# Attention over four images: the last exponentials split by queries, one query projection and the output products moved to other steps, the range check on ScalarE

## The diff under test

- `extra`: the projection of the second half of an image's queries (`qk`, piece 3) moves from the image before to step 0 of the image itself; the y products of the image before move from steps 0 and 8 to steps 6 and 14, and to 8 and 11 in the last image; the other projections shift. Their copies, statistics and the multiplications before them move along. The number of extra turns stays 38.
- Last step: the exponentials are made for all four heads by halves of the queries (two of 4 x 256 columns) in place of one head and three heads; the sums take the last step last, one piece after the other.
- In the last image, the inversion of slice 6's sums comes one step earlier.
- Range check: the first seven slices' sums are compared on GpSimd as before; the last slice's are compared by signs on ScalarE, straight from the last sums. The count runs before the last y product and the flag is written before the last copy of y; VectorE reads it while GpSimd makes the root.
- The last slice is scaled on VectorE, and its addition and store go in two halves.

```diff
 BN_EPS = 1e-5
 BANK = 512
-QK_FIRST = (7, 8, 10, 11)
-QK_LATER = (2, 3, 4, 5)
+QK_FIRST = (7, 8, 10)
+QK_LATER = (3, 4, 5)
 V_FIRST = (12, 13)
-V_LATER = (10, 11)
+V_LATER = (8, 10)
+Y_LATER = (6, 14)
+Y_LAST = (8, 11)
 PIECES = 2
 WARM = 10
...
         o_last = sb("o_last", [P, BANK])
         rec_last = sb("rec_last", [P, BANK])
-        in_range = sb("in_range", [P, 3, B * NH * SC])
-        bad = sb("bad", [1, B * NH * SC + 1])
+        EARLY = (B * NH - 1) * SC
+        CHECKS = EARLY + 2 * PIECES
+        within = sb("within", [P, 2, EARLY])
+        in_range = sb("in_range", [P, CHECKS])
+        signs = sb("signs", [P, 2, BANK // PIECES])
+        sign_sums = sb("sign_sums", [P, 2 * PIECES])
+        bounds = sb("bounds", [P, 3])
+        bad = sb("bad", [1, CHECKS + 1])
         with_max = sb("with_max", [1, 1], I32)
         row = sb("row", [P, 4])
...
             return QK_FIRST if b == 0 else QK_LATER
+        def y_steps(b):
+            return Y_LAST if b == B - 1 else Y_LATER
         def v_steps(b):
...
                  4: ("first", 0, 5, qk_by_act, 3),
                  STEPS + 13: ("means", 2, 0, means_taken, 3),
-                 2 * STEPS + 6: ("means", 2, 1, means_taken, 4)}
+                 2 * STEPS + 7: ("means", 2, 1, means_taken, 4)}
         for b in range(B):
             f = b * NH
             if b:
-                extra[b * STEPS] = ("y", b - 1, 0, y_ready, f - 1)
+                extra[b * STEPS] = ("qk", b, 3, qk_by_act, 3 + b * 4)
                 extra[b * STEPS + 1] = ("sums", b - 1, 1, sums_taken, f)
-                extra[b * STEPS + MC] = ("y", b - 1, 1, y_ready, f)
+                for n, g in enumerate(y_steps(b)):
+                    extra[b * STEPS + g] = ("y", b - 1, n, y_ready, f - 1 + n)
             extra[b * STEPS + MC + 1] = ("sums", b, 0, sums_taken, f + 1)
             if b < B - 1:
...
             parts = [range(i, j) for i, j in zip(cuts, cuts[1:])]
             groups[s] = [(part[0], [(at + h) % BANKS for h in part]) for part in parts]
-            for j, part in enumerate(parts):
-                freed += [(exp_done, exps[s] + j + 1)] * len(part)
+            if s < B * STEPS - 1:
+                for j, part in enumerate(parts):
+                    freed += [(exp_done, exps[s] + j + 1)] * len(part)
+            else:
+                at_last = [(at + h) % BANKS for h in range(HEADS)]
+                runs = sorted({0, HEADS} | {h for h in range(1, HEADS) if at_last[h] == 0})
+                parts = [range(i, j) for _ in range(PIECES) for i, j in zip(runs, runs[1:])]
+                freed += [(exp_done, exps[s] + len(parts))] * HEADS
             exps.append(exps[s] + len(parts))
             if s and s - 1 in extra:
...
             freed.append(None)
+        def exps_of_piece(i):
+            runs = exps[B * STEPS] - exps[B * STEPS - 1]
+            return exps[B * STEPS - 1] + (i + 1) * runs // PIECES
         def home(*what):
...
         LAST_SUMS = [home("last", 0, i)[:, 0:BANK // PIECES] for i in range(PIECES)]
+        STORES = [(f, slice(0, BANK)) for f in range(last_f)]
+        STORES += [(last_f, slice(i * BANK // 2, (i + 1) * BANK // 2)) for i in range(2)]
+        def of_x(f, cols):
+            b, n = divmod(f, NH)
+            return x_sb[:, 0, b, n * BANK + cols.start:n * BANK + cols.stop]
         @block.sync
...
                         wait(sp, skip_done, b + 1)
                         sp.dma_start(out_d[b, 1], x_sb[:, 1, b]).then_inc(out_sent, DMA)
-            turn_sums(B * NH - 1)
-            for f in range(B * NH):
+            for i, (f, cols) in enumerate(STORES):
                 b, n = divmod(f, NH)
-                sp.wait_ge(res_ready, f + 1)
-                sp.dma_start(out_d[b, 0][:, n * BANK:(n + 1) * BANK], y_sb[:, f, :]).then_inc(out_sent, DMA)
-            sp.wait_ge(out_sent, (B + B * NH) * DMA)
+                sp.wait_ge(res_ready, i + 1)
+                sp.dma_start(out_d[b, 0][:, n * BANK + cols.start:n * BANK + cols.stop], y_sb[:, f, cols])\
+                    .then_inc(out_sent, DMA)
+            sp.wait_ge(out_sent, (B + len(STORES)) * DMA)
         @block.gpsimd
...
             nc.gpsimd.tensor_tensor(centre[:], ident[:], group_avg[:], ALU.subtract).then_inc(const_made, 1)
+            for value, col in ((-LEAST, 0), (MOST, 1), (0.5 - BANK // PIECES, 2)):
+                nc.gpsimd.memset(bounds[:, col:col + 1], value).then_inc(bounds_made, 1)
             def reciprocal_roots(i):
...
             pool.wait_ge(rec_done, last_f)
-            pool.wait_ge(sums_in, B * NH * DMA)
-            nc.gpsimd.tensor_copy(sums_all[:, last_f], sums_c[:, last_f % NH]).then_inc(range_parts, 1)
-            pool.wait_ge(range_parts, 1)
             flat = sums_all[:].rearrange("p f e -> p (f e)")
-            nc.gpsimd.tensor_scalar(in_range[:, 0], flat, LEAST, None, ALU.is_ge).then_inc(range_parts, 1)
-            nc.gpsimd.tensor_scalar(in_range[:, 1], flat, MOST, None, ALU.is_le).then_inc(range_parts, 1)
-            pool.wait_ge(range_parts, 3)
-            nc.gpsimd.tensor_tensor(in_range[:, 2], in_range[:, 0], in_range[:, 1], ALU.mult).then_inc(range_known, 1)
+            nc.gpsimd.tensor_scalar(within[:, 0], flat, LEAST, None, ALU.is_ge).then_inc(range_parts, 1)
+            nc.gpsimd.tensor_scalar(within[:, 1], flat, MOST, None, ALU.is_le).then_inc(range_parts, 1)
+            pool.wait_ge(range_parts, 2)
+            nc.gpsimd.tensor_tensor(in_range[:, 0:EARLY], within[:, 0], within[:, 1], ALU.mult).then_inc(range_known, 1)
             def bn_root(times):
...
                     else:
                         wait(act, sums_done, image * NH + n + 1)
+                if s == B * STEPS - 1:
+                    for cols in LAST_COLS:
+                        for i, j in zip(runs, runs[1:]):
+                            nc.scalar.activation(probs[:, s % RING, i:j, cols],
+                                                 banks[:, at_last[i]:at_last[j - 1] + 1, cols], ACT.Exp,
+                                                 scale=SCALE).then_inc(exp_done, 1)
+                    return
                 for h, at in groups[s]:
                     nc.scalar.activation(probs[:, s % RING, h:h + len(at)], banks[:, at[0]:at[-1] + 1], ACT.Exp,
...
                     if b == 1 and g == 14:
                         take_means(2, 0)
-                    if b == 2 and g == 7:
+                    if b == 2 and g == 8:
                         take_means(2, 1)
                     if b and g == 1:
                         take_o(f - 1)
-                        take_y(f - 2)
+                        take_qk(b, 3)
+                    if b and g - 1 in y_steps(b):
+                        take_y(f - 2 + y_steps(b).index(g - 1))
                     if b and g == 2:
                         take_sums(f - 1)
                     if g == MC + 1:
                         take_o(f)
-                        if b:
-                            take_y(f - 1)
                     if g == MC + 2:
                         take_sums(f)
...
-            wait(act, sums_in, last_f * DMA)
+            act.wait_ge(bounds_made, 3)
+            def signs_of(i):
+                for j, scale in enumerate((1.0, -1.0)):
+                    made = nc.scalar.activation(signs[:, j], LAST_SUMS[i], ACT.Sign, bias=bounds[:, j:j + 1], scale=scale,
+                                                accum_out=sign_sums[:, 2 * i + j:2 * i + j + 1])
+                return made
             act.wait_ge(last_sums, 2)
-            nc.scalar.copy(sums[:, LAST_COLS[1]], LAST_SUMS[1]).then_inc(last_sums_second, 1)
+            signs_of(1).then_inc(signs_made, 1)
             act.wait_ge(last_rec, 1)
-            nc.scalar.copy(sums[:, LAST_COLS[0]], LAST_SUMS[0]).then_inc(sums_taken, 1)
-            act.wait_ge(last_sums_second, 1)
+            act.wait_ge(signs_made, 1)
+            signs_of(0).then_inc(signs_made, 1)
+            act.wait_ge(signs_made, 2)
+            nc.scalar.activation(in_range[:, EARLY:], sign_sums[:], ACT.Sign, bias=bounds[:, 2:3]).then_inc(range_last, 1)
             take_y(last_f - 1)
+            act.wait_ge(count_done, 1)
+            nc.scalar.activation(bad[:, 0:CHECKS], home("count", 0, 0)[0:1, 0:CHECKS], ACT.Sign, bias=1.0,
+                                 scale=-1.0 / P, accum_out=bad[:, CHECKS:]).then_inc(bad_known, 1)
+            act.wait_ge(bad_known, 1)
+            nc.scalar.activation(with_max[:], bad[:, CHECKS:], ACT.Sign).then_inc(flag_ready, 1)
             act.wait_ge(stats_taken, 1)
             nc.scalar.copy(y_sb[:, last_f, :], home("y", B - 1, 1)).then_inc(y_ready, 1)
-            act.wait_ge(count_done, 1)
-            nc.scalar.activation(bad[:, 0:B * NH * SC], home("count", 0, 0)[0:1, 0:B * NH * SC], ACT.Sign, bias=1.0,
-                                 scale=-1.0 / P, accum_out=bad[:, B * NH * SC:]).then_inc(bad_known, 1)
-            act.wait_ge(bad_known, 1)
```

(72 more changed lines are left out.)

## The program it belongs to

```python
g = _gn(x)
qkv = jnp.einsum('oc,bcn->bon', w_qkv, g[:, :128].reshape(B, 128, N)).reshape(B, 3, 4, 32, N)
q, k, v = (qkv[:, 0], qkv[:, 1], qkv[:, 2])
attn = jax.nn.softmax(jnp.einsum('bhdn,bhdm->bhnm', q, k) * 32 ** -0.5, axis=-1)
out = jnp.einsum('bhnm,bhdm->bhdn', attn, v).reshape(B, 128, N)
out = jnp.einsum('oc,bcn->bon', w_proj, out)
mean = out.mean(axis=(0, 2), keepdims=True)
var = out.var(axis=(0, 2), keepdims=True)
out = (out - mean) * jax.lax.rsqrt(var + BN_EPS) * gamma[None, :, None] + beta[None, :, None]
return x + jnp.concatenate([out.reshape(B, 128, H, W), g[:, 128:]], axis=1)
```

## The kernel as it stood

| what | value |
|---|---|
| median of 3 runs | 196.09 us (195.71 to 196.27) |
| profiled execution's own time | 195.59 us |
| its span | 193.9 us |
| PE, DVE, ACT busy | 177.4, 167.3, 155.7 us |
| PE busy, 20 to 50 us; 61 to 100 us | 30.00 of 30.00; 39.00 of 39.00 us |
| PE busy, 140 to 152 us; 152 to 170 us | 11.34 of 12.00; 17.16 of 18.00 us |
| last exponentials end | 175.19 us |
| o_n of slice 6 (waited 1.76 us for the reciprocals) | 175.89, 0.69 us |
| statistics of slice 6 | 180.48, 0.69 us |
| flag of the range check written | 183.40, 0.20 us |
| last batch factor ready | 184.31 us |
| last additions; last store issued | 185.71, 5.64 us; 191.4 us |

### One profiled run, no edit

The page is one execution under the profiler, slowest core; times in us unless marked ns, Lnnn a source line. Parts: engine busy times, 40 slices in busy tenths (PEclk is TensorE's granted clock), DMA queues, the critical chain, the costliest instruction groups (busy, mean ns, idle before and its releaser), DMA issues.

```text
span 193.9 us, 5104 instructions
## 1 busy us (share of the span) xinstructions
PE 177.4 (92%) x2172; PEld 51.0 (26%) x2172; DVE 167.3 (86%) x172; ACT 155.7 (80%) x211; POOL 9.0 (5%) x21
## 2 busy tenths in 40 slices
PE   7899999999999999999999999999999989999300
PEld 7734322223322221242222222241121112123100
DVE  2579999879999999597899986899998979997774
ACT  2158889989899898988898988989988997993383
POOL 4100050000000000000000002000000000000400
PEclk9999999999999999999999999999999999999965
DMA  5891000000100010000100010000300012015037
GB/s 158 303 411 54 0 0 3 0 5 13 50 0 5 0 30 29 0 5 5 54 3 2 2 57 0 5 5 28 136 3 2 7 54 112 2 45 231 2 138 300
DMA packets 7155, 10.95 MB, mean 56 GB/s; under 512 B 2780, under 2 KB 3804, under 8 KB 7132
## 3 DMA queue, kind: packets, MB, share of 16 engines
q1 hardware_dynamic: 6412, 10.28, 14.6%
q10 hardware_dynamic: 720, 0.33, 0.7%
HBM read 6.29 MB, written 4.25 MB: 54 GB/s over the span
## 4 chain that ended last, share of the span: by engine, by line
PE 60%; DVE 17%; DMA 10%; issue 7%; ACT 3%; POOL 1%; ACTq 0%; SPq 0%; DVEq 0%; POOLq 0%
PE banks L652 24%; PE banks L668 21%; DVE acc L920 8%; PE banks L587 5%; DMA rec<-rec_d 5%; DVE y_sb L1065 3%; PE banks L612 2%; DMA rec_d<-rec_c 2%; PE banks L679 2%; PE banks L599 2%; PE banks L622 2%; ACT probs L457 2%; DMA x_sb<-in_x 2%; DVE x_sb L894 1%; DVE y_stats L939 1%
## 5 line engine op out<-in xcount | busy, mean ns | idle before, releaser
L457 ACT ACTIVATE probs<-banks 128x1024 f32<-128x1024 f32 (+2 forms) x148 | 125.4, 908 | 18.6 <-PE banks L652 16.6
L920 DVE TENSOR_TENSOR acc<-acc,probs 128x2048 f32<-128x2048 f32 x46 | 105.1, 2285 | 5.8 <-ACT probs L457 5.2
L652 PE MATMUL banks<-qk 32*64 32x512 f32 x1024 | 71.3, 612 | 0.0
L668 PE MATMUL banks<-probs,v_T 128*32 128x512 f32 x512 | 67.7, 604 | 0.0
L652 PEld LDWEIGHTS banks<-qk 32*64 32x64 f32 x1024 | 15.0, 129 | 45.2 <-ACT probs L457 34.9
L668 PEld LDWEIGHTS banks<-probs,v_T 128*32 128x32 f32 x512 | 10.4, 108 | 50.9 <-ACT probs L457 28.4
L920 DVE TENSOR_TENSOR acc<-probs 128x2048 f32<-128x2048 f32 x8 | 18.3, 2284 | 4.2 <-ACT probs L457 4.2
L587 PE MATMUL banks<-xn,w_T 128*32 128x512 f32 x96 | 12.5, 592 | 0.0
L368 POOL TENSOR_TENSOR r<-g_var,half 128x1 f32<-128x1 f32 (+2 forms) x3 | 4.5, 1488 | 112.9 <-DVE g_var L867 112.9
L813 DVE BATCH_NORM_STATS2 stats<-x_sb 128x6 f32<-128x512 f32 x14 | 9.0, 684 | 0.0
L622 PE MATMUL banks<-o_n,w_T 128*32 128x512 f32 x56 | 7.3, 595 | 1.5 <-DVE o_n L934 1.5
(11 more groups left out here) (83 smaller groups left out, 77.4 us busy)
## 6 DMA issues: line engine op xcount, KB each, us to landing
x_sb<-in_x SPq DMA_DIRECT2D x7, 512.0 KB, 6.3
out<-x_sb SPq DMA_DIRECT2D x4, 512.0 KB, 2.7
out<-y_sb SPq DMA_DIRECT2D x8, 256.0 KB, 2.1
rec<-rec_d SPq DMA_DIRECT2D x7, 256.0 KB
x_sb<-in_x ACTq DMA_DIRECT2D x2, 128.0 KB, 3.2
x_sb<-in_x SPq DMA_DIRECT2D x2, 128.0 KB, 3.0
w_rows<-in_L_conv_w_qkv SPq DMA_DIRECT2D x1, 192.0 KB, 3.3
sums_c<-sums SPq DMA_DIRECT2D x8, 8.0 KB
```

The costliest lines, as they stand in the source:

```text
L457: nc.scalar.activation(probs[:, s % RING, h:h + len(at)], banks[:, at[0]:at[-1] + 1], ACT.Exp, scale=SCALE).then_inc(exp_done, 1)
L652: made = nc.tensor.matmul(banks[wide, into[h]], qk[rows, b % 2, 1, keys], qk[rows, b % 2, 0, n * BANK:(n + 1) * BANK], start=True, stop=True)
L668: made = nc.tensor.matmul(ps_o[rows], v_T[:, b % 2, m, rows], probs[:, s % RING, h], start=(m == 0), stop=(m == MC - 1))
L920: nc.vector.tensor_tensor(acc[:, n], old, probs[:, s % RING], ALU.add).then_inc(add_done, 1)
```

## Forecast, written ahead of the run

Bounds: TensorE and ScalarE exchanging score banks inside the images, where stalls can be won, and the tail's path through the last products. 1.7 + 0.45 + 0.4 + 0.1 = 2.65 us, taken as 2.5: 193.6 us, range 192.4 to 195.2.

## Measured

Run time went down by 1.5%.

Four runs of the changed kernel have a median of 193.28 us (193.16 to 193.71), four of the kernel before 196.03 us (195.71 to 196.27): ratio 0.9854, 95% interval 0.9808 to 0.9900, so 2.75 us and 1.5% faster. The profiled execution took 193.71 us, its span is 191.9 us against 193.9 us.

A forecast was written before the change was run, and what follows sets the result against it.

The forecast's parts named there:

- The steps: Last image: TensorE's two waits for o_n go once the moved products find it ready, 0.86 plus 0.8, together 1.7 us.
- the place given to the second: Second wait for o_n, 0.8 us, placed at step 56 of the last image, behind the multiplication in step 7.
- To the last statistics: Tail: split last exponentials and earlier inversion let the last statistics start at about 180.95, not 181.41, 0.45 us.
- Scaling behind the flag: Tail: the flag comes about 2.5 us earlier, so ScalarE's scaling can follow the last factor, about 0.4 us.
- Scaling the last slice on VectorE and halving its store: End of the tail: expected to give 0 to 0.2 us, entered in the sum as 0.1.
- The other side: Moved products meet o_n or a bank not free; three later images each lose 0.86 us, only the tail gains: 197.0 us.

## Review

### Why the prediction was right

It forecast 193.6 us; 193.28 us was measured, a gain of 2.75 us against 2.5. The main cause is what it named first: TensorE twice waited for o_n, the output times its reciprocals, and the moved products no longer do. That is 1.29 of the 2.22 us that the two traces differ by behind the first scores. The kernel before with the moves alone, the earlier inversion among them, took 193.71 us against 196.16, ratio 0.9852, the same as the whole change (0.9854) within the error; behind the first scores it gained 2.0 us. With the earlier inversion alone both long steps stayed and the time was 195.27 against 196.22; in its trace the stretch from the last scores to the end shrank by 0.59 us.

- **The steps: forecast 1.7 us, measured 1.29.** That the two waits go was right, and so was the place given to the second. The first step shrank from 3.76 to 2.90 us; the second from 3.95 to 2.90, 1.05 us and not the 0.84 of its wait alone, for the wait's own length is less than what the step loses. The term that failed is the net: no new wait was foreseen for the last image, and there was one. The step behind the moved product grew from 2.90 to 3.47 us. TensorE waits 0.50 us for ScalarE's copy of the raw output. Two things hold that copy, and they end almost together: ScalarE's copy of y ahead of it (until 159.27 us) and o_n, which reads what the copy overwrites (until 159.36); it starts at 159.45. With the product a step earlier o_n came no sooner, since the product's statistics then stood ahead of it on VectorE, and the step was 3.93 us. With o_n ahead of an addition, and the product two steps earlier, the step was 3.57 us: there ScalarE copied straight behind its exponentials, 0.83 us after o_n was ready. ScalarE's order is thus enough to hold TensorE. A kernel with the two copies exchanged was not tried; by the trace the exchange alone would leave the copy behind o_n.
- **To the last statistics: forecast 0.45 us, measured 0.60.** From the end of the last exponentials they start after 6.22 us before and 5.62 after. That the gain of split exponentials is what comes through on the path of the values' products, the y product of slice 6, its copy and its statistics was borne out: with the last exponentials by heads again, the last statistics started 0.66 us later, and none of it lay behind that product. Inverting slice 6's sums a step earlier, alone, brought 6.22 to 5.90; halves and the new order of the sums (one group of matmuls behind the last exponentials and not two) brought the other 0.29, so the inversion did half of the work.
- **Scaling behind the flag: forecast 0.4 us, measured 0.52, with the reason only half borne out.** Scaling started 1.26 us behind the flag in the kernel before and 1.25 us with the inversion alone, while the distance to the last factor was 0.55 and 0.34: the flag released it. But with the moves alone, where the flag's code is that of before, it started 0.97 us behind the flag and 0.05 us behind the factor. The earlier flag was therefore not needed for this gain. In all three the branch that reads it ends about 0.84 us behind the flag; what differs is the rest, 0.42 us in the first two and at most 0.13 in the third, and why stays open. The traces do not bear it out here: they list transfers of the kind "instruction" by themselves (23 on the page of the kernel before), and in that kernel there is no DMA packet at all between the flag (183.60 us) and the first scaling (184.86), nor any there with the inversion alone.
- **Scaling the last slice on VectorE and halving its store: forecast 0 to 0.2 us, measured nothing.** From first scaling to end: 9.04 us before, 9.17 after, 9.17 with the moves alone. The term was small and came to nothing, for the end does not wait for the last store's operand. It follows the first store: from its issue to the end are 7.5 us before and 7.6 after, with the 16 DMA engines 98 and 99% busy at 372 GB/s. With the old range check under the new scaling the additions took 5.03 us in place of 5.61 and ended as early behind the first scaling, yet the end came 9.81 us behind it: VectorE spent 0.98 us between the last factor and its scaling, and so the first store was issued 0.56 us later. The check on ScalarE pays for a cost that the new scaling brought.
- **The other side: 197.0 us if the moved products met something not free.** Its own figures, three times 0.86 us lost and 0.95 gained in the tail, add up to 197.7. It happened in one of the three later images and cost 0.57 us, not 0.86; in the other two every step with an extra stayed at 2.89 to 2.92 us (the two with group means 2.58 and 2.45).

Sum of the traces, with spans known to 0.1 us: 1.29 + 0.60 + 0.52 - 0.06 (the chain to the last factor, 2.96 us against 2.90) - 0.13 = 2.22 us behind the first scores. The forecast had 2.65 for the same parts. The medians say 2.75, with an interval from 1.96 to 3.76; the rest is within the spread of the start, so that the median came within 0.3 us of the forecast is in part luck.

### What to carry to other kernels

Where steps have one length, subtract neighbouring starts on the engine that sets them: a step longer than its kind shows a loss in full, while the wait beside it shows only part of it (0.84 us of 1.05). A product whose operand comes through two transfers belongs several steps behind it, and independent work into the place that it leaves; but check each moved copy too, since the engine that makes it takes its list in order and may be late for its next customer. And split a tail change before believing its parts: here the one-line earlier inversion gave as much in front of the last statistics (0.32 us) as the split exponentials with the new order of the sums (0.29 us), and the scaling on VectorE gave nothing. Where the last stores fill the DMA engines, what counts is how early the first one is issued, and not how soon the last operand of the last one is ready.

### What the runs showed of the hardware

- Reading the reciprocals back spread takes long between issue and use. In the kernel before the transfer is issued at 154.09 us for 0.54 us, and o_n, whose wait the trace puts down to it, starts at 159.13, 5.04 us after the issue. The Trainium skill, page "Perfetto Trace Analysis", section "Summary: the profiler window per engine type", says that the window reported for such a transfer leaves the movement of the data out. The trace agrees: the row of the issue, 0.54 us, is a tenth of the 5.04.
- The first scores came at 12.78 us in the trace with the exponentials by heads and at 11.33 in that of the changed kernel, whose code is the same there. The same filler matmuls took 2.25 us in the late one and 1.50 in the early one (12 records), though the granted clock is 1.00 for that stretch in both. Both had the same later step lengths. What slows the opening stays open.
- VectorE spent 0.98 us between its last factor and the next instruction when the flag was read and branched on there. With the flag read during GpSimd's root, 1.63 us ahead of the last factor, it spent 0.09 us (182.70 to 182.79).
- The stores of 2 MB at the end kept the core's 16 DMA engines 98 to 101% busy at 372 to 377 GB/s over 4 us in each of three kernels.
